# Five plain transfers issued by ScalarE, and another order of users in a shared PSUM bank

### What is the reference?

```python
def _L0_xcond_ref(query, key, value, tau, delta, Wq, bq, Wk, bk, Wv, bv, Wo, bo):
    q = _split_heads(query @ Wq.T + bq)
    k = _split_heads(key @ Wk.T + bk)
    v = _split_heads(value @ Wv.T + bv)
    scores = jnp.einsum('bhqd,bhkd->bhqk', q, k)
    scores = scores * tau[:, :, None, None] + delta[:, None, None, :]
    scores = scores / jnp.sqrt(jnp.asarray(DK, scores.dtype))
    p_attn = jax.nn.softmax(scores, axis=-1)
    x = jnp.einsum('bhqk,bhkd->bhqd', p_attn, v)
    x = x.transpose(0, 2, 1, 3).reshape(query.shape[0], -1, H * DK)
    return x @ Wo.T + bo

x = x + _L0_xcond_ref(_layernorm(x), ctx_1024, ctx_1024, condB_tau[:, None], fside_BxS2_0, ...)
x = x + _L0_ffn_ref(_layernorm(x), ...)   # untouched by the change: top-2 experts for values and outputs
```

### What was edited?

Five transfers of each batch (context, x, the residual's x, the first residual sum's store, the value weights) are issued by ScalarE and no longer by SyncE. In SyncE's step the store of second norm (`store_x2`) comes behind all keys and queries. The order in bank 4 becomes first norm (unit 1), queries (2), second norm (3, was 0 of the next step's numbering), first maxima (6, was 8), attended (7, was 5), with the waits that go with it; the output projection goes from unit 6 to 8, and operations of VectorE and ScalarE move accordingly, the low part of the keys' second half ahead of `attended`. GpSimd's `c_low` comes ahead of `inverse_root2`.

```diff
@@ sync
             def step(b):
-                if has(b + 1):
-                    load_values(b + 1)
-                if has(b + 3):
-                    load_ctx(b + 3)
-                    load_x(b + 3)
                 if has(b):
                     maxima(b, 1)
                 if has(b + 2):
                     stack_k(b + 2, 0)
+                    stack_k(b + 2, 1)
+                    stack_q(b + 2)
                 if has(b - 2):
                     store_x2(b - 2)
-                if has(b + 2):
-                    stack_k(b + 2, 1)
-                    stack_q(b + 2)
-                if has(b - 1):
-                    store_x1(b - 1)
                 if has(b + 1):
                     maxima(b + 1, 0)
-                if has(b):
-                    load_residual(b)
@@ gpsimd
+                if has(b + 3):
+                    c_low(b + 3)
                 if has(b - 1):
                     inverse_root2(b - 1)
-                if has(b + 3):
-                    c_low(b + 3)
@@ scalar
+            def load_ctx(b):
+                act.wait_ge(s["c_lo"], b)
+                act.dma_start(cst[:], dr["ctxT"][b]).then_inc(s["ctx_in"], 16)
+            def load_x(b):
+                act.wait_ge(s["xn"], b)
+                act.dma_start(xin[:], dr["x"][b]).then_inc(s["x_in"], 16)
+            def load_residual(b):
+                if b:
+                    act.wait_ge(s["x2"], b)
+                    act.wait_ge(s["x1_out"], 16 * b)
+                act.dma_start(xb[:], dr["x"][b]).then_inc(s["xb_in"], 16)
+            def store_x1(b):
+                act.wait_ge(s["x1"], b + 1)
+                act.dma_start(dr["x1scr"][b], x1[:]).then_inc(s["x1_out"], 16)
+            def load_values(b):
+                if b >= 2:
+                    act.wait_ge(s["v_hi"], b - 1)
+                act.dma_start(t["v_full"][:, :, b * VCH:b * VCH + VCH], dr["vw"][:, :, b * VCH:b * VCH + VCH]).then_inc(s[f"vst_in{b % 2}"], 16)
@@ scalar, step
-                    if u == 0 and has(b - 2):
-                        x2_high(b - 2)
                     if u == 1 and has(b + 2):
                         x_copy(b + 2)
+                    if u == 1 and has(b + 3):
+                        load_ctx(b + 3)
+                        load_x(b + 3)
+                    if u == 2 and has(b - 1):
+                        load_residual(b - 1)
                     if u == 2 and has(b - 1):
                         weighted_copy(b - 1)
+                    if u == 3 and has(b + 1):
+                        load_values(b + 1)
...
+                    if u == 4 and has(b - 2):
+                        x2_high(b - 2)
+                    if u == 6 and has(b + 1):
+                        max_high(b + 1, 0)
-                    if u == 6 and has(b - 1):
+                    if u == 7 and has(b - 1):
                         attention_copy(b - 1)
-                    if u == 9 and has(b + 1):
-                        max_high(b + 1, 0)
...
+                    if u == 11 and has(b - 1):
+                        store_x1(b - 1)
@@ vector, step
-                    if u == 0 and has(b - 2):
-                        x2_low(b - 2)
...
+                    if u == 1 and has(b - 2):
+                        x2_norm(b - 2)
+                    if u == 4 and has(b + 2):
+                        k_low(b + 2, 1)
                     if u == 4 and has(b - 1):
                         attended(b - 1)
-                    if u == 4 and has(b + 2):
-                        k_low(b + 2, 1)
+                    if u == 4 and has(b - 2):
+                        x2_low(b - 2)
...
-                    if u == 7 and has(b + 2):
+                    if u == 6 and has(b + 2):
                         values(b + 2, 0)
-                    if u == 7 and has(b - 1):
+                    if u == 6 and has(b + 1):
+                        max_low(b + 1, 0)
+                    if u == 8 and has(b + 2):
+                        values(b + 2, 1)
+                    if u == 9 and has(b - 1):
                         residual_sum(b - 1)
-                    if u == 9 and has(b + 2):
-                        values(b + 2, 1)
-                    if u == 9 and has(b + 1):
-                        max_low(b + 1, 0)
-                    if u == 10 and has(b - 1):
-                        x2_norm(b - 1)
@@ tensor: the order in bank 4
             def x_transpose(b):
-                if has(b - 4):
-                    pe.wait_ge(s["x2_lo"], b - 3)
...
             def max_transpose(b, n):
-                if n:
+                if n and has(b - 2):
+                    pe.wait_ge(s["at"], b - 1)
+                elif n:
                     pe.wait_ge(s["m_lo"], 2 * b + 1)
-                elif has(b - 2):
-                    pe.wait_ge(s["at"], b - 1)
...
+                elif has(b - 3):
+                    pe.wait_ge(s["x2_lo"], b - 2)
...
             def attention_transpose(b):
-                if has(b + 3):
-                    pe.wait_ge(s["qf"], 2 * (b + 3) + 2)
+                if has(b + 2):
+                    pe.wait_ge(s["m_lo"], 2 * (b + 2) + 1)
...
             def x2_transpose(b):
+                if has(b + 4):
+                    pe.wait_ge(s["qf"], 2 * (b + 4) + 2)
-                if has(b + 2):
+                elif has(b + 2):
                     pe.wait_ge(s["m_lo"], 2 * (b + 2) + 2)
@@ tensor, step
-                    if u == 0 and has(b - 2):
-                        x2_transpose(b - 2)
...
                     if u == 3 and has(b - 1):
                         weighted_transpose(b - 1)
-                    if u == 5 and has(b - 1):
-                        attention_transpose(b - 1)
+                    if u == 3 and has(b - 2):
+                        x2_transpose(b - 2)
                     if u == 6 and has(b + 2):
                         v_project(b + 2, 0)
                         v_project(b + 2, 1)
-                    if u == 6 and has(b - 1):
-                        output_project(b - 1)
+                    if u == 6 and has(b + 1):
+                        max_transpose(b + 1, 0)
                     if u == 7 and has(b):
                         weighted(b, 0)
-                    if u == 8 and has(b + 1):
-                        max_transpose(b + 1, 0)
+                    if u == 7 and has(b - 1):
+                        attention_transpose(b - 1)
                     if u == 8 and has(b + 2):
                         v_project(b + 2, 2)
+                    if u == 8 and has(b - 1):
+                        output_project(b - 1)
```

More of the change, by code:

```diff
@@ L172, in cross_block @@
             "wk_in", "wq_in", "wv_in", "wo_in", "small_in", "w_hi", "w_lo", "d_q", "d_hi", "d_lo", "d_out", "tau", "consts", "keep", "zeros0", "zeros1", "zeros2", "v_ones", "fixed0", "fixed1", "fixed2", "blank",
-            "vst_in", "v_hi", "v_lo",
[1 row of a table added]
             "ctx_in", "x_in", "xb_in", "c_hi", "c_lo", "st", "mv", "ve", "rstd", "xn", "xb", "xT", "xt",
@@ L189, in _ @@
         def _(sp):
[L190 to L204, removed]
             def stack_k(b, half):
@@ L248, in store_x2 @@
                 sp.dma_start(dr["x2scr"][b], x2s[:].bitcast(F32)).then_inc(s["x2_out"], 16)
[L250 to L255, removed]
-            def step(b):
-                if has(b + 1):
-                    load_values(b + 1)
-                if has(b + 3):
-                    load_ctx(b + 3)
-                    load_x(b + 3)
+            def step(b):
                 if has(b):
@@ L266, in step @@
                     stack_k(b + 2, 0)
+                    stack_k(b + 2, 1)
+                    stack_q(b + 2)
                 if has(b - 2):
                     store_x2(b - 2)
-                if has(b + 2):
-                    stack_k(b + 2, 1)
-                    stack_q(b + 2)
-                if has(b - 1):
-                    store_x1(b - 1)
                 if has(b + 1):
                     maxima(b + 1, 0)
-                if has(b):
-                    load_residual(b)
-            load_ctx(0)
+            sp.dma_start(cst[:], dr["ctxT"][0]).then_inc(s["ctx_in"], 16)
             sp.dma_start(flat(w_full["wk"]), dr["wk"]).then_inc(s["wk_in"], 16)
-            load_x(0)
+            sp.dma_start(xin[:], dr["x"][0]).then_inc(s["x_in"], 16)
             for o, a in ((d_in, dr["delta"]), (bk[:], dr["bk"]), (bq[:], dr["bq"]), (tau4[:], spread(dr["tau"], 0, 128)),
@@ L331, in v_split @@
             def v_split(b):
-                pool.wait_ge(s["vst_in"], 16 * b + 16)
+                pool.wait_ge(s[f"vst_in{b % 2}"], 16 * (b // 2) + 16)
                 hi = t["v_hi"][:, :, b * VCH:b * VCH + VCH]
@@ L576, in step @@
                         k_low(b + 2, 0)
-                    if u == 0 and has(b - 2):
-                        x2_low(b - 2)
                     if u in S_AT and has(b + 1):
                         maximum(b + 1, S_AT.index(u))
+                    if u == 1 and has(b - 2):
+                        x2_norm(b - 2)
```

(29 more changed lines are left out.)

### Where does the old version spend its time?

How to read it: one execution, slowest core, us unless ns; L and a number is a source line. 1 busy time by engine, 2 the same in 40 slices (tenths; PEclk the granted TensorE clock), 3 DMA queues, 4 the chain that set the end, 5 groups by cost and what they waited for, 6 DMA issues and landing times. The chain is left out here.

```text
span 1272.5 us, 21926 instructions
## 1 busy us (share of the span) xinstructions
PE 1121.5 (88%) x7682; PEld 967.3 (76%) x7682; DVE 913.5 (72%) x2016; ACT 458.6 (36%) x1128; POOL 193.8 (15%) x177
## 2 busy tenths in 40 slices
PE   3677878878877699999999999999979999999998
PEld 2566767767765487788888879998967888888887
DVE  4565665666753569978878865656558898898896
ACT  2143444444433232322222223434434344344343
POOL 5032322322321220000000002343302000000000
PEclk9797998998987799999999999989979999999999
DMA  6676677766750701101100014557566656766653
GB/s 125 119 116 130 120 118 138 118 131 121 121 100 23 244 25 34 48 25 47 33 25 34 21 32 137 148 143 211 147 213 209 221 198 217 231 219 208 220 200 107
DMA packets 169911, 161.63 MB, mean 127 GB/s; under 512 B 61132, under 2 KB 162208, under 8 KB 169824
## 3 DMA queue, kind: packets, MB, share of 16 engines
q1 hardware_dynamic: 169824, 160.50, 49.1%
HBM read 113.71 MB, written 22.53 MB: 107 GB/s over the span
## 5 line engine op out<-in xcount | busy, mean ns | idle before, releaser
L1542 PE MATMUL ps<-c_ow,c_wh 128*128 (+1 forms) x896 | 319.4, 401 | 12.6 <-DVE c_wl L1497 12.6
L1543 PE MATMUL ps<-c_ow,c_wl 128*128 (+1 forms) x896 | 252.6, 282 | 0.0
L1154 DVE SCALAR_TENSOR_TENSOR b_acc<-ps,b_gate,b_acc 128x128 f32<-128x128 f32 x672 | 184.6, 343 | 55.1 <-ACT b_acc L1039 54.1
L1542 PEld LDWEIGHTS ps<-c_ow,c_wh 128*128 128x128 f32 x896 | 170.2, 190 | 55.9 <-issue 11.3
L1481 ACT CAST c_wh<-ps 128x512 fp32r<-128x512 f32 x224 | 131.3, 587 | 192.8 <-DVE ps L1503 153.8
L1284 PE MATMUL ps<-v_hi,b_x2r 128*128 128x512 f32 x560 | 183.9, 399 | 3.1 <-DVE b_acc L1154 3.1
L564 DVE TENSOR_REDUCE a_nm<-ps 112x2 f32<-112x750 f32 x128 | 120.0, 937 | 79.3 <-PE ps L699 77.3
L1543 PEld LDWEIGHTS ps<-c_ow,c_wl 128*128 128x128 f32 x896 | 171.0, 191 | 0.0
L1497 DVE TENSOR_TENSOR c_wl<-ps,c_wh 128x512 fp32r<-128x512 f32 x224 | 153.8, 687 | 19.9 <-ACT c_wh L1481 11.2
L1503 DVE TENSOR_TENSOR ps<-c_cx,c_gb 128x512 f32<-128x512 f32 x224 | 154.1, 711 | 19.3 <-DMA c_gb<-gscr 12.5
L1039 ACT ACTIVATE b_acc<-ps,b_gate 128x128 f32<-128x128 f32 x224 | 80.5, 369 | 231.6 <-PE ps L1284 205.8
(11 more groups left out here) (155 smaller groups left out, 1705.1 us busy)
## 6 DMA issues: line engine op xcount, KB each, us to landing
c_gb<-gscr SPq DMA_DIRECT2D x56, 1024.0 KB, 5.0
a_kst<-a_kh SPq DMA_DIRECT2D x64, 188.0 KB
c_ow_full<-in_ow SPq DMA_DIRECT2D x8, 1024.0 KB, 7.9
vscr<-b_acc SPq DMA_DIRECT2D x14, 512.0 KB, 2.6
b_vb<-vscr SPq DMA_DIRECT2D x16, 448.0 KB, 4.4
cscr<-b_cs SPq DMA_DIRECT2D x32, 224.0 KB, 2.4
c_cx<-cscr SPq DMA_DIRECT2D x7, 1024.0 KB, 5.8
a_cst<-in_ctxT SPq DMA_DIRECT2D x16, 376.0 KB, 4.0
```

Source lines behind the costliest of these rows:

```text
L1154: v.scalar_tensor_tensor(out=acc[i % 2][:, half, h], in0=PS[:, bank(i, n), k * P:(k + 1) * P], scalar=gate[:, H * (i - GROUPS[group(i)][0] ...
L1542: mm(PS[:, 4 + 2 * slot + i], wh[q][:, e, r], ow[:, he], start=(first and e == 0), stop=False, skip_group_check=True)
L1543: m = mm(PS[:, 4 + 2 * slot + i, 0:D], wl[q][:, e, r], ow[:, he, 0], start=False, stop=False, skip_group_check=True)
```

### What were the times without the change?

| | before |
|---|---|
| time, median of 3 | 1280.45 us |
| profiled execution | 1274.33 us, span 1272.5 us |
| PE / DVE / ACT / POOL busy over the span | 88% / 72% / 36% / 15% |
| window 200 to 400 us: PE busy | 153.53 us |
| window 200 to 400 us: DVE, ACT, POOL busy | 125.02, 81.24, 55.46 us |
| window 200 to 400 us: granted clock, DMA share | 0.90, 0.62 |

### What happened to the run time?

Faster: a run takes 1.3% less time than it did.

The kernel took 1261.1 us after the change (median of four runs, 1255.48 to 1273.13), against 1280.43 us before (median of four). The ratio is 0.9868 with a 95% interval from 0.9829 to 0.9908; by the medians 19 us less. The profiled executions lie closer together, 1274.33 and 1261.46 us, so traces show 12.8 us of it.

A forecast was written before the change was run, and what follows sets the result against it. The first stage was taken as bound by SyncE's queue up to the first maxima: 1.47 + 0.63 - 0.35 = 1.75 us a batch, over some 14 steady batches 24 us, 1280 - 24 = 1256 us, range 1226 to 1272.

The forecast's parts named there:

- 14 batches at 1.75 us: SyncE's chain to the first maxima: 1.47 + 0.63 - 0.35 = 1.75 us saved a batch, 24 us over some 14 steady batches.
- SyncE's queue alone decides when they are issued: First stage: the first maxima come at 210.85, behind ten issues of keys and queries and the store of x1.
- Ending TensorE's stop for attended: First stage: transposition at unit 7 removes this wait, 1.7 us a batch; not counted, TensorE only reaches the maxima's wait sooner.
- the wait ahead of unit 0: TensorE's wait for the first maxima's transfer, 2.6 us a batch before; about 2.5 us was to stay.
- The term of 0.63 us: VectorE: the low part of the keys goes ahead of attended, 202.46 - 201.83 = 0.63 us a batch sooner.
- the exchange of stores on SyncE's queue: Ahead of the maxima, the store of x1 goes out (1.47 us) and the store of x2 comes in (0.35 us).
- a recovering clock: TensorE's slow clock (mean 0.90 from 200 to 400 us) mostly stays; recovery would gain more, hence the range's low end.
- the way to slower: ScalarE's issues delay exponentials and copies, TensorE waits in unit 3: 2.5 us on the chain, 1291 us; chance of slower 0.11.

### Why the time fell, and what of the prediction held

The prediction was 1256 us, faster, in a range of 1226 to 1272; 1261.1 us was measured. The direction and the size held. The sum behind it, 14 batches at 1.75 us, held in part, and that the number came so close is partly luck: of its terms only 0.63 us came out, a cost that it lacked took nearly all that the queue gained, and gains that it lacked, in the clock and in the last batches, made up for that. Which edit paid is shown by runs; why part of it came by TensorE's clock is not.

- **The main cause is the new order in bank 4 and of the work around it; in the steady batches the gain hangs on the low part of the keys' second half going ahead of attended on VectorE.** With the new order alone, all transfers still issued by SyncE, the kernel took 1261.81 us, a ratio to before of 0.982 (0.9782 to 0.9857), as much as the whole change gave (0.9868, 0.9829 to 0.9908). With the five transfers moved to ScalarE and the old order it took 1281.63 us, 0.9975 (0.9946 to 1.0003). With the whole change but the low part put back behind attended it took 1272.67 us, for 1282.93 us of the kernel before: 10.3 us gained and no longer 19.3. That ratio, 0.9923 (0.9876 to 0.997), lies clear of the new order's alone and overlaps a little with the whole change's. In the trace a steady batch then takes 23.21 us again, for 23.11 before and 22.32 after; what is left of the gain lies in the last batches. The other parts of the order (second norm in unit 3, the output projection in unit 8, GpSimd's `c_low`) were not tried one by one.
- **The low part pays only together with the later places of attended and the maxima.** In the kernel before, that exchange alone made it slower, 1287.43 us for 1281.45 without it in the same series, a ratio of 1.0043 (1.0011 to 1.0076): TensorE's stop for attended in unit 5 grew from 1.7 to 2.2 us, and the maxima, transposed behind it in unit 8, were issued 0.4 us later in the batch, right behind their own low part in unit 9. The prediction held that SyncE's queue alone decides when they are issued; in the kernel before, that low part ended only 0.25 us sooner. With the maxima at unit 6 and attended at unit 7 it ends 3.8 us sooner, and the queue decides.
- **Ending TensorE's stop for attended is not itself a gain: right in the steady batches.** The prediction did not count the 1.7 us of this stop, because the engine then only waits longer for the maxima. Filled with 14 idle instructions of 1.68 us, the stop vanished and the kernel took 1281.33 us, a ratio of 0.9991. After the change the wait ahead of unit 0 was 2.56 us a batch, as predicted (about 2.5), though the chain to it came out otherwise than it was added up.
- **The term of 0.63 us for the low part of the keys going first was right:** from the start of unit 4 to its end it took 3.22 us before and 2.58 after.
- **The step that failed is the exchange of stores on SyncE's queue, 1.47 us out and 0.35 us in, a gain of 1.12.** From the end of the low part, over ten issues of keys and queries and one store, to the end of the maxima's issue the chain lost only 0.36 us, 9.14 to 8.78, and none of it by the exchange: the issue of the store of x1 (first residual sum) took 0.74 us in the mean before, that of the store of x2 (second norm), which took its place, 0.75 after. Of the 0.36 us, 0.25 is the wait for the maxima's low part that fell away. The 1.47 us were read from one batch; in most batches the store of x1 took about 0.6 us, and the 0.35 us of the store of x2 are those of its old place. In some batches one issue on this queue takes about a microsecond more, and not always the store's. In this batch of the kernel before (timeline, SyncE's queue) it was the last of the queries:

```profile
254.69 1.95 SPq L236 DMA_DIRECT2D a_qst<-a_ql  x1
256.68 0.60 SPq L252 DMA_DIRECT2D x1scr<-a_xb  x1
257.32 1.35 SPq L242 DMA_DIRECT2D a_qst<-a_mx  x2
```

- **A term was missing: the maxima land later behind their issue.** It took 1.28 us from the end of their issue to unit 0 before and 2.23 after, 0.95 us a batch, which eats what the chain gained (0.64 + 0.36 = 1.00). The traces show what stands ahead of them. The store of x2, 224 KB, is now issued right ahead of the maxima on the same queue. Before, it had landed some 10 us ahead of the end of their issue; after, it lands 1.61 us behind it in the mean (0.47 to 3.58), and unit 0 starts 0.5 to 0.8 us behind its landing in each of the eleven batches. The prediction counted the store's issue and not its data. The longest case (its view, then the timeline):

```profile
L232 SPq DMA_DIRECT2D x2scr<-a_x2s x1: 542/542/542, 248.3 to 248.3; - x1
...
DMA to landing us min/median/max: 5.5/5.5/5.5
```

```profile
248.93 1.35 SPq L226 DMA_DIRECT2D a_qst<-a_mx  x2
...
254.35 0.45 PE L720 MATMUL ps<-a_qst,a_kst 128*125 128x224 f32 x2 [2.87 <-DMA a_qst<-a_mx]
```

  The store lands at 253.8, and unit 0 starts at 254.35. No run puts this store behind the maxima, so its share and that of the queries still on their way are not separated. Nor is the share of ScalarE's queue: with all transfers on SyncE and the new order the way from issue to unit 0 took 1.69 us, but also 1.71 with the transfers on ScalarE and the low part put back. The loads on ScalarE's queue did land later: the value weights 8.7 us (median) after their issue, for 3.5 on SyncE's queue before. The Trainium skill, "DMA: Bandwidth & Descriptors", section "Queues, rings and completion order", says that each DMA engine serves in turn the queues that have work for it; the later landing of these loads agrees with that, though no run here shows the turns themselves.
- **Another gain was only in the prediction's range, as a recovering clock, and not in its sum: the first four units of a batch took 8.73 us for 9.47.** TensorE ran 1.86 us of a batch at 1.2 GHz, for 4.86 before. Two neighbouring batches after show the price (windows from unit 0 to unit 4; the third number from the end is the granted clock):

```profile
187.35:195.27 7.92, 7.66 (x91) 6.79 (x92) 4.89 (x9) 3.55 (x8) 0.46 (x1) 1.00 0.50 105
...
209.23:218.65 9.42, 9.15 (x92) 7.93 (x92) 4.58 (x8) 3.50 (x8) 0.00 (x0) 0.82 0.58 78
```

  The same units took 7.92 us at 1.00 and 9.42 us at 0.82. So nearly all of the net gain of a steady batch, 0.79 us, stands in these units, while the rest of the batch came out even (13.64 to 13.59); with all transfers on SyncE the same order gave 8.82 and 13.13. Putting the low part back took most of it away: 9.23 us here, with 4.03 us at 1.2 GHz, and a new stop of 0.84 us for it ahead of the values' projection. Why the clock is held longer in the new order stays open: TensorE's idle time as such does not tell it, for with the 14 idle instructions that was 3.26 us a batch (4.16 after the change, 4.72 before) and the time at 1.2 GHz 5.29 us.
- **The ends were left out of the sum.** Batch 14, which has no keys to stack, went from 21.64 to 17.90 us, and the way from the last unit 0 to the end of the last store's issue from 27.9 to 24.9 us. TensorE stood still 6.65 us of batch 14 before, 1.74 for attended and 2.08 for the maxima among them, and 2.90 us after, with no stop of over 1 us. With the low part back behind attended both stayed short, 17.54 and 24.0 us, so this gain goes with the other places and not with the low part's. No run separates the ends further.
- **ScalarE took the five issues, 71 of 78 at 0.32 to 0.63 us and the rest at up to 1.56, without harm that can be measured,** so the way to slower, in which these issues delay ScalarE's copies, did not come about. The wait for the scaled queries in unit 3 was 0.3 us at most.

### What carries over to other kernels?

Where an engine stops twice in a loop, ask which stop the loop's length hangs on: filling the other gave nothing here (1281.33 us for 1281.45). Follow that one back to what it is queued behind, and put the operation that starts the queue ahead of those that nobody waits for yet; this may need their users moved first. Take an issue's cost from many batches and not from one row, and count the data ahead of an urgent transfer in its queue, not only the issues.

### What did the runs show of the hardware that was not expected?

- Times of one kernel spread with the granted clock: the runs after took 1255.48 us at a mean clock of 0.968, 1260.73 and 1261.46 at 0.960, and 1273.13 at 0.948. That spread is nearly as large as the change's worth.
- Idle products on TensorE went with a slightly higher clock and saved no time. With 28 instructions a batch the mean granted clock of the whole execution was 0.949 (five runs) for 0.938 (14 runs) without, and the time 1296.55 us for 1282.93; with 14 it was 0.945 (ten runs) for 0.939 (19 runs), and the time 1281.33 us for 1281.45. One execution of each does not show it: the steady batches of the profiled ones had 2.79, 5.29 and, without any, 4.86 us at 1.2 GHz.
- A small transfer issued right behind a store of 224 KB on the same queue was of use 0.5 to 0.8 us after that store had landed, up to 4.07 us after the end of its own issue, where 1.22 us were enough in the kernel before.
- The store of the same 112 KB took 0.34 us to issue on ScalarE's queue, mostly about 0.6 us on SyncE's behind ten other issues, and 0.39 us there behind the maxima.
